# Causal attention stage: sums of exponentials from products with ones, small mask products, router products by columns

### What is the reference?

```python
q_c = q[:, :, qs:qe]                                  # after layernorm, projection, rotary
scores = jnp.einsum('bhqd,bhkd->bhqk', q_c, k_c) * scale
scores = jnp.where(allowed[None, None], scores, -jnp.inf)
attn = jax.nn.softmax(scores, axis=-1)
chunks.append(jnp.einsum('bhqk,bhkd->bhqd', attn, v_c))
...
h = h + (y @ Wo + bo)
logits = _layernorm(h) @ router_w.T                   # 8 experts
```

### Which lines change?

The mask products become sixteen of 32 x 32 (weights) over 512 columns, one for each pair of row group and column group, and are issued before the wait for the queries. The exponentials have no accumulator. Once the probabilities are transposed, TensorE multiplies them by a matrix of ones, which puts the sum of each head into 32 rows of bank 7, in the layout of the values (`add_up`); VectorE takes the reciprocal of that whole bank, 128 x 512, and multiplies y by it (`scale_y`). The spread on GpSimd, the transposes of the reciprocals and their copy are gone. The router's weights are now the stationary side, 32 columns for each quarter of the contraction, into four column groups at once (`route`); VectorE copies these parts (`take_parts`), and one product with a 0/1 matrix adds them up (`add_parts`), with ScalarE copying the logits. The orders of ScalarE and VectorE are changed: the last group's exponentials come an iteration later, and the maxima come ahead of y_low and norm_h2. At the host, the mask, the router's weights and the new matrix are laid out for this.

```diff
--- before.py
+++ after.py
...
@@ -597,12 +601,6 @@
                                               sin_sb[:, a:a + half].unsqueeze(1).to_broadcast([P, NH + NG, half]), ALU.mult)
                 last.then_inc(sin_done, 1)
 
-            def spread_recip(t):
-                pool.wait_ge(recip_done, t + 1)
-                pool.sem_inc(pool_held, 1)
-                pool.tensor_copy(recip_d[:].rearrange("p j g d -> p g j d"),
-                                 recip[:].rearrange("p (g j) -> p g j", j=4).unsqueeze(3).to_broadcast([P, NG, 4, HD])).then_inc(spread, 1)
-
             def move_v(t):
                 pool.wait_ge(v_taken, t + 1)
                 if not known(t) or t > 0:
...
@@ -634,9 +630,7 @@
         @block.scalar
         def _(act):
             nc.scalar.copy(ident_16[:], ident[:])
-            for g in range(NG):
-                last = nc.scalar.copy(mask_16[:, g, :], mask_f[:])
-            last.then_inc(consts_16, 1)
+            nc.scalar.copy(mask_16[:], mask_f[:]).then_inc(consts_16, 1)
             nc.scalar.copy(wo_hi[:], wo_stage).then_inc(w_hi_done, 1)
 
             def xT_high(t):
@@ -655,13 +649,17 @@
                 act.wait_ge(kT_full, t + 1)
                 nc.scalar.copy(kT[:], bank[6][:, 0:P]).then_inc(kT_taken, 1)
 
-            def exps(t):
-                for g in range(NG):
+            def take_logits(t):
+                act.wait_ge(logits_full, t + 1)
+                nc.scalar.copy(logits[:, bass.ds(t * NE, NE)], bank[6][:, P:P + NE]).then_inc(logits_taken, 1)
+
+            def exps(t, groups):
+                for g in groups:
                     act.wait_ge(max_done, 4 * t + g + 1)
                     for j in range(4):
                         h = 4 * g + j
                         last = nc.scalar.activation(probs[:, g, j, :], bank[g][:, j * P:(j + 1) * P], ACT.Exp,
-                                                    bias=neg_max[:, h:h + 1], accum_out=sums[:, h:h + 1])
+                                                    bias=neg_max[:, h:h + 1])
                     last.then_inc(exp_done, 1)
 
             def take_probs_T(t):
@@ -669,10 +667,6 @@
                     act.wait_ge(pT_full, 4 * t + g + 1)
                     nc.scalar.copy(probs_T[:, g, :], bank[g][:]).then_inc(pT_taken, 1)
 
-            def take_recip_T(t):
-                act.wait_ge(rT_full, t + 1)
-                nc.scalar.copy(recip_T[:], bank[4][:]).then_inc(rT_taken, 1)
-
             def y_high(t):
                 act.wait_ge(y_done, t + 1)
                 nc.scalar.activation(y_hi[:].rearrange("p j t -> p (j t)"), y[:], ACT.Identity, bias=bv_sb[:]).then_inc(y_hi_done, 1)
@@ -682,21 +676,24 @@
                 nc.scalar.copy(xn2_T[:].rearrange("p k t -> p (k t)"), bank[7][:]).then_inc(xn2_T_taken, 1)
 
             def iteration(i, new, mid, routed, next_norm):
-                if new:
-                    take_v(i)
                 if routed:
                     take_xn2_T(i - 3)
                 if mid:
+                    exps(i - 1, (3,))
+                if new:
+                    take_v(i)
+                if mid:
                     take_probs_T(i - 1)
-                    take_recip_T(i - 1)
                 if new:
                     take_qT_kT(i)
                 if next_norm:
                     xT_high(i + 1)
+                if routed:
+                    take_logits(i - 3)
                 if mid:
                     y_high(i - 1)
                 if new:
-                    exps(i)
+                    exps(i, (0, 1, 2))
 
             xT_high(0)
             iteration(0, True, False, False, True)
...
@@ -754,10 +751,6 @@
                 dve.wait_ge(sin_done, t + 1)
                 nc.vector.tensor_tensor(rot[:], rope_c[:], rope_s[:], ALU.add).then_inc(rope_done, 1)
 
-            def reciprocals(t):
-                dve.wait_ge(exp_done, 4 * t + 4)
-                nc.vector.reciprocal(recip[:], sums[:]).then_inc(recip_done, 1)
-
             def maxima(t):
                 for g in range(NG):
                     dve.wait_ge(s_full, 4 * t + g + 1)
@@ -766,7 +759,9 @@
 
             def scale_y(t):
                 dve.wait_ge(pv_full, t + 1)
-                dve.wait_ge(rT_taken, t + 1)
+                dve.wait_ge(sums_full, t + 1)
+                nc.vector.reciprocal(recip_T[:], bank[7][:]).then_inc(recip_done, 1)
+                dve.wait_ge(recip_done, t + 1)
                 nc.vector.tensor_tensor(y[:], bank[5][:], recip_T[:], ALU.mult).then_inc(y_done, 1)
 
             def y_low(t):
@@ -790,9 +785,9 @@
                     dve.wait_ge(xn2_stored, 16 * t)
                 norm(t, xn2, h2[:], mv2, rstd2, rstd2_done, xn2_done)
 
-            def take_logits(t):
-                dve.wait_ge(logits_full, t + 1)
-                nc.vector.tensor_copy(logits[:, bass.ds(t * NE, NE)], bank[5][:, PAIR:PAIR + NE]).then_inc(logits_taken, 1)
+            def take_parts(t):
+                dve.wait_ge(parts_full, t + 1)
+                nc.vector.tensor_copy(parts[:], bank[5][:, PAIR:PAIR + P]).then_inc(parts_taken, 1)
 
             def iteration(i, new, mid, late, routed, next_norm):
                 if new:
@@ -801,27 +796,25 @@
                     stats_of_h1(i + 1)
                 if new:
                     take_k(i)
-                if mid:
-                    reciprocals(i - 1)
                 if next_norm:
                     norm_h1(i + 1)
+                if routed:
+                    take_parts(i - 3)
                 if new:
                     rope(i)
                 if late:
                     residual_sum(i - 2)
                     stats_of_h2(i - 2)
-                if routed:
-                    take_logits(i - 3)
                 if mid:
                     scale_y(i - 1)
                 if next_norm:
                     xT_low(i + 1)
+                if new:
+                    maxima(i)
                 if mid:
                     y_low(i - 1)
                 if late:
                     norm_h2(i - 2)
-                if new:
-                    maxima(i)
 
             stats_of_h1(0)
             norm_h1(0)
@@ -853,10 +846,8 @@
 
             def transpose_x(t):
                 pe.wait_ge(xn1_done, t + 1)
-                if not known(t) or t > 1:
-                    pe.wait_ge(rT_taken, t - 1)
-                elif t == 1:
-                    pe.wait_ge(q_taken, 1)
+                if not known(t) or t > 0:
+                    pe.wait_ge(q_taken, t)
                 for kt in range(KT):
                     last = nc.tensor.transpose(bank[4][:, kt * P:(kt + 1) * P], xn1[:, kt * P:(kt + 1) * P], ident[:])
                 last.then_inc(xT_full, 1)
@@ -882,11 +873,16 @@
                     pe.wait_ge(h2_done, t - 1)
                 nc.tensor.transpose(bank[6][:, 0:P], rot[:, NH:, :].rearrange("p g d -> p (g d)"), ident[:]).then_inc(kT_full, 1)
 
-            def scores(t):
+            def mask(t):
                 if not known(t) or t > 0:
                     pe.wait_ge(pT_taken, 4 * t)
-                for g in range(NG):
-                    nc.tensor.matmul(bank[g][:], ident_16[:], mask_16[:].rearrange("p g k -> p (g k)"), start=True, stop=False)
+                    pe.sem_inc(pe_held, 1)
+                for c in range(4):
+                    for g in range(NG):
+                        r, q = slice(HD * g, HD * g + HD), slice(HD * c, HD * c + HD)
+                        nc.tensor.matmul(bank[g][q, :], ident_16[r, r], mask_16[r, c].unsqueeze(1).to_broadcast([HD, 4, P]), start=True, stop=False)
+
+            def scores(t):
                 pe.wait_ge(qT_taken, t + 1)
                 pe.wait_ge(kT_taken, t + 1)
                 for j in range(4):
@@ -903,21 +899,20 @@
                         last = nc.tensor.transpose(bank[g][:, j * P:(j + 1) * P], probs[:, g, j], ident[:])
                     last.then_inc(pT_full, 1)
 
-            def transpose_recip(t, new):
-                pe.wait_ge(spread, t + 1)
-                if new:
-                    pe.wait_ge(q_taken, t + 2)
+            def add_up(t, new):
+                if new:
+                    pe.wait_ge(qT_taken, t + 2)
                 else:
-                    pe.wait_ge(rT_taken, t)
-                for j in range(4):
-                    last = nc.tensor.transpose(bank[4][:, j * P:(j + 1) * P], recip_d[:, j].rearrange("p g d -> p (g d)"), ident[:])
-                last.then_inc(rT_full, 1)
+                    pe.wait_ge(xn2_T_taken, t - 1)
+                for g in range(NG):
+                    last = nc.tensor.matmul(bank[7][g * HD:(g + 1) * HD, :], ones[:], probs_T[:, g, :], start=True, stop=True)
+                last.then_inc(sums_full, 1)
 
             def weigh_values(t):
                 pe.wait_ge(pT_taken, 4 * (t + 1))
                 pe.wait_ge(v_moved, t + 1)
                 if not known(t) or t > 1:
-                    pe.wait_ge(logits_taken, t - 1)
+                    pe.wait_ge(parts_taken, t - 1)
                 else:
```

(53 more changed lines are left out.)

### What does the profiler show before the change?

One profiled execution on the slowest core, in us unless ns is written; L12 is line 12 of the kernel. 1 busy time (PEld: TensorE's weight loads), 2 busy tenths in 40 slices (PEclk: granted clock), 3 DMA queues, 4 the chain that ended last, 5 costly groups with the idle time before them and its releaser, 6 DMA issues. The chain is left out here.

```text
span 1486.5 us, 31975 instructions
## 1 busy us (share of the span) xinstructions
PE 1376.9 (93%) x10161; PEld 1075.0 (72%) x10162; DVE 813.7 (55%) x1574; ACT 775.6 (52%) x2986; POOL 613.4 (41%) x736
## 2 busy tenths in 40 slices
PE   6999999999998699999999999972689999999996
PEld 6988898898887577878787878762456666666654
DVE  5555545544555377777777777747333333333332
ACT  6676766767675177777777777751122222222221
POOL 2456644454442132323232323215445555555553
PEclk9999999999998699999999999985799999999998
DMA  7233433243222412121212121219655555555554
GB/s 269 65 128 127 136 118 106 92 133 108 90 99 85 169 43 79 59 82 56 85 56 85 56 85 56 76 45 303 198 94 92 97 88 96 86 97 89 95 86 70
DMA packets 73100, 151.70 MB, mean 102 GB/s; under 512 B 13424, under 2 KB 15088, under 8 KB 72688
## 3 DMA queue, kind: packets, MB, share of 16 engines
q0 software_dynamic: 32256, 79.78, 23.7%
q1 hardware_dynamic: 40816, 71.56, 14.7%
HBM read 81.81 MB, written 69.50 MB: 102 GB/s over the span
## 5 line engine op out<-in xcount | busy, mean ns | idle before, releaser
L663 ACT ACTIVATE b_probs<-b_bank,b_neg_max 128x128 f32<-128x128 f32 x512 | 179.3, 403 | 61.3 <-DVE b_neg_max L764 61.3
L252 ACT ACTIVATE a_probs<-a_bank,a_neg_max 128x64 f32<-128x64 f32 x512 | 152.7, 406 | 77.3 <-DVE a_neg_max L334 77.3
L1336 PE MATMUL d_bank<-halves,d_xg_T_hi 128*128 x576 | 188.4, 409 | 2.3 <-DVE d_xg_T_lo L1260 2.3
L1160 POOL DMA_INDIRECT out<-d_y,d_idx_out x72 | 116.0, 1611 | 148.2 <-DMA out<-d_y,d_idx_out 110.6
L590 POOL TENSOR_TENSOR b_rstd<-b_var,b_minus_half 128x1 f32<-128x1 f32 x64 | 35.1, 548 | 326.6 <-DVE b_var L723 323.9
L386 PE MATMUL a_bank<-a_x_hi,wqkv_hi 128*128 128x256 f32 x512 | 145.7, 285 | 12.4 <-DVE wqkv_lo L293 9.9
L1352 PE MATMUL d_bank<-weights_arena,d_hidden_T 128*128 x288 | 143.3, 620 | 10.5 <-issue 8.6
L386 PE MATMUL a_bank<-a_x_hi,wqkv_lo 128*128 128x256 f32 x512 | 145.4, 284 | 0.0
L386 PE MATMUL a_bank<-a_x_lo,wqkv_hi 128*128 128x256 f32 x512 | 145.4, 284 | 0.0
L252 ACT ACTIVATION_READ_ACCUMULATOR a_probs<-a_bank,a_neg_max 128x1 f32 x512 | 138.4, 300 | 0.0
L245 ACT ACTIVATE a_k_blk<-a_bank,a_bqk_sb 32x256 f32<-32x256 f32 x256 | 119.3, 466 | 33.2 <-PE a_bank L386 30.0
(11 more groups left out here) (198 smaller groups left out, 3522.4 us busy)
## 6 DMA issues: line engine op xcount, KB each, us to landing
halves<-halves_dram POOLq DMA_DIRECT2D x16, 1024.0 KB, 13.9
a_x_raw<-x_pairs SPq DMA_DIRECT2D x16, 512.0 KB, 4.1
weights_arena<-w POOLq DMA_DIRECT2D x32, 256.0 KB, 3.3
h_dram<-h_out SPq DMA_DIRECT2D x32, 256.0 KB, 2.0
h1b_dram<-a_h1b SPq DMA_DIRECT2D x32, 256.0 KB, 4.2
halves_dram<-chunk_hi POOLq DMA_DIRECT2D x32, 256.0 KB, 2.3
halves_dram<-chunk_lo POOLq DMA_DIRECT2D x32, 256.0 KB, 2.9
next_h<-h_dram SPq DMA_DIRECT2D x32, 256.0 KB, 2.8
```

The source lines that it names most:

```text
L252: last = nc.scalar.activation(probs[a][:, h, :], bank[2 * a + i][:, (h % 8) * SEG:(h % 8 + 1) * SEG], ACT.Exp, bias=neg_max[a][:, h:h + 1] ...
L663: last = nc.scalar.activation(probs[:, g, j, :], bank[g][:, j * P:(j + 1) * P], ACT.Exp, bias=neg_max[:, h:h + 1], accum_out=sums[:, h:h + 1])
L1160: pool.indirect_dma_start(out_dram, bass.IndirectOffsetOnAxis(idx_out[par][:, 0:1], 0), y[par][:], None, compute_op=ALU.add).then_inc(adde ...
L1336: last = nc.tensor.matmul(bank[2 + par][:], x[:, kt], w, start=n == 0, stop=n == 3 * KT - 1)
```

### How long did it take before?

| | us |
|---|---|
| time, median of 3 runs | 1483.35 (1482.72 to 1488.88) |
| profiled execution, its time | 1488.04 |
| its span | 1486.5 |
| TensorE busy (whole span) | 1376.9 (93%) |
| VectorE busy | 813.7 (55%) |
| ScalarE busy | 775.6 (52%) |
| GpSimd busy | 613.4 (41%) |
| 700 to 800 us, inside the causal stage: TensorE busy | 100.00 |
| VectorE, ScalarE, GpSimd busy there | 76.22, 71.88, 28.92 |
| granted TensorE clock there, share of full speed | 1.00 |

### What did the forecast say?

TensorE sets the pace in the causal stage, but the reciprocal delays xT_lo and its projection: plus 3.4 us, less 0.5 for the router, is 2.9 us a tile, 93 us for 32 tiles, giving 1576 us, range 1553 to 1600.

### What happened to the run time?

| | before | after |
|---|---|---|
| time, median, us | 1483.66 (1482.72 to 1488.88) | 1633.99 (1632.03 to 1638.37) |
| span of the profiled execution, us | 1486.5 | 1630.5 |
| 700 to 800 us: TensorE busy, us | 100.00 | 85.74 |
| VectorE, ScalarE busy there, us | 76.22, 71.88 | 73.00, 46.88 |
| granted TensorE clock there | 1.00 | 0.86 |

The kernel became slower, by a ratio of 1.10 (95% interval 1.0979 to 1.102), 150 us. The prediction was 1576 us, with 1600 us as the upper end of its range.

A forecast was written before the change was run, and what follows sets the result against it.

The forecast's parts named there:

- the reciprocal decides: VectorE, between the sums and y: widening from 16 to 512 elements per partition makes it an estimated 3.35 us, up to 3.9.
- The path from the products with v to the projection: Causal stage, each tile: sums, reciprocal, y and xT_lo before the next projection grow from 3.55 to 6.9 us.
- TensorE's idle time: Causal stage: TensorE will idle nearly 3 us in each tile.
- The small terms: TensorE: router's 1.06 us falls by about 0.5; removed transposes, smaller masks and added products with ones (about 1.0 us) nearly cancel.
- the router's products: TensorE, router in each tile: its 1.06 us should fall by about 0.5 us.
- A tile at full clock: Causal stage: plus 3.4 us path, less 0.5 for the router, is 2.9 us more a tile, 93 us for 32.
- The step that failed: TensorE in the causal stage: a lower granted clock from its idling could add to the time; no size given.
- The rival named: Wide reciprocal streams at 0.7 us, path keeps its slack, about 1478 us; chances given: 0.03 faster, 0.04 within 0.5%.
- The gain expected there: In the streaming-reciprocal case, cheaper masks and router on TensorE are a gain, giving about 1478 us.

### Why was the prediction wrong?

The main cause of the outcome is one VectorE instruction on the path that feeds TensorE. The reciprocal of 128x512 sums takes 3.36 us, and stands between the sums and y, behind which comes xT_lo, for which the next projection waits. With a plain copy in its place (y is then multiplied by the sums), and all the rest of the change kept, the kernel took 1493 us instead of 1634, 0.3% over the kernel before. The 150 us are, by absolute times: about 5 us for the rest of the change (a tile takes 15.01 us with it and 14.93 before, which is 2.6 of them), 1570.8 - 1493.1 = 78 us for TensorE's wait at full clock, and 1634.0 - 1570.8 = 63 us for the clock that falls when TensorE is idle in that wait (1571 us is the time with the wait filled by products that nobody reads, while the projection starts as late as without them, 6.80 us from the start of the products with v for 6.81); the 4 us left are about what the kernel before differed between the two measurements (1483.7 and 1488.0). The 1571 us are one execution, and executions of one kernel differ by up to 6 us here, so each of these parts is known to a few us.

- That the reciprocal decides: right. Its length was worked out from three small ones (194, 253 and 353 ns at 8, 16 and 32 elements) as 3.35 us; it took 3.36, and 1.75 at 256 elements. The Trainium skill, VectorE: DVE Perf Modes, section First, the fixed hardware budget, tells that a reciprocal is an iterative divide with a repeat count of 8; if a repeat is a cycle, that would be an estimated 8.3 ns an element at that page's 0.96 GHz. The trace has 6.3 ns, and the measurement decides; what agrees is that it is several times the cost of a copy, which takes 0.69 us for 512.
- The path from the products with v to the projection, forecast at 6.9 us: 6.81. TensorE's idle time, forecast at nearly 3 us: 2.51.
- The small terms: the router's products, forecast to save 0.5 us, went by the starts from 0.91 to 0.36 us. The change of masks (0.96 to 0.37 us), the four transposes that are gone (0.43) and the products with ones (0.97) were forecast to nearly cancel, and these three do, to 0.05 us. Two terms had no price: the product that adds up the router's parts (0.32 us) and a wait of 0.29 us in each tile for the copies of the probabilities. They took back what the router's products saved; with a copy in place of the reciprocal a tile took 0.08 us more than before.
- A tile at full clock was forecast at 14.93 + 2.9 = 17.8 us. With the wait filled by idle products it took 17.60 us, the kernel 1571 us: the sum itself was good to 5 us.
- The step that failed is the clock. The prediction said that a lower granted clock could add to the time, put nothing for it into the sum, and let the range end at 1600. It was the second largest term: 63 us, 2 us a tile, and it alone takes the time from 1571 us, inside the range, to 1634. In each of the last 28 tiles an idle stretch of 2.51 us came with a stretch at a clock of 0.50, 3.4 us long in two tiles of five and 6.8 us in the other three, in which products of the projection start 0.43 us apart instead of 0.23. The trace of the kernel before had a price for it: at 0.50, in the first tile of the stage, the twelve 512-column products of a projection took 507.14 - 502.29 = 4.85 us from the first start to the last, and 2.67 in the later tiles. 2.18 us more in each of 32 tiles would have been an estimated 70 us. The Trainium skill, TensorE: Matmul & The Clock Gate, section HAM oscillation, describes this pattern, in which a wait in every pass of a loop lets the engine fall to 1.2 GHz and the next group of products starts slow; the waits there are for transfers, and longer than the 2.51 us here. The trace agrees with the pattern in four of five tiles, where the clock has fallen when the projection starts; in the fifth it falls 1.0 us later. The window of that slow projection in the kernel before:

```profile
502.30:507.20 4.90, 4.90 (x12) 3.83 (x13) 2.13 (x1) 0.00 (x0) 0.00 (x0) 0.50 0.53 112
```

- The rival named, that a wide reciprocal streams at 0.7 us, is what the kernel with the copy did: it would have been 1493 us and not the 1478 us given for it. The gain expected there from the cheaper masks and router products was taken back by the terms above.

How often the clock falls followed the idle time in one piece, though not that alone. In the last 28 tiles of the kernel after, an idle time of 1.23 us (half of the reciprocal) came with 2 slow stretches, 2.07 us (three extra products) with 8, and the kernel took 1582 us, 2.51 us with 28. In the kernel before with the wide reciprocal added, 2.24 us gave 15 of 28 and 1592 us, 2.45 us gave 27 of 28 and 1600 us. The slow stretches there lasted 3.4 us, never 6.8, and cost only 0.5 to 0.75 us a tile, since a wait of about 0.65 us for a copy of ScalarE, behind the projections, went away in the slow tiles. What makes them longer in the kernel after was not settled.

### What carries over to other kernels?

Take reciprocals before values are spread, not after: a reciprocal costs 6.3 ns an element on VectorE where a copy of 512 takes 0.69 us in all, so a form that turns 16 reciprocals a row into 512 adds 3 us wherever it stands on the path. When a forecast has TensorE idle in one piece in each pass of a loop (2.07 us brought a slow stretch in 8 of 28 passes here, 2.51 us in all), price the clock into the sum, not into a remark: read the trace for the starts of equal products at either level, and test by filling the wait with products that nobody reads. If such a filler makes the kernel faster (63 us here), the clock is what is being paid.

### What was not expected of the hardware?

- More work made the kernel faster: three extra bf16 products of 128x256 a tile, 0.44 us less of idle time, took the kernel from 1634 to 1582 us.
- The slow stretch does not begin with the wait: in four of five tiles the granted clock fell in the last 0.6 to 1.1 us of 2.51 us of idle time, and in the fifth it was 1.00 through the idle time and fell 1.0 us into the work after it. It then was 0.50 for 3.4 us in two of these tiles and for 6.8 us in three.
- Waits of the same length in the same kernel can be followed by a slow stretch or not: of two idle times of 2.2 us, 18 us apart, one was followed by 4.3 us at a clock of 1.00, the next by 4.3 us at 0.61. The longest idle time in the kernel after, 2.83 us in the fourth tile, had no slow stretch behind it.
